# Logit differences by an adding DMA and a rounding on ScalarE, and spreads in two transfers

## What was changed

A difference is now made in three steps. SyncE copies the negated rows of logit 0 from `stage[2]` to a stage buffer by DMA; GpSimd issues a DMA that adds the rows of logit n from DRAM onto it; ScalarE rounds the sum to bf16 into `ring`. ScalarE also negates the rows of logit 0 in place, once for each block. Each spread is issued as two DMAs, one for each head. The order of issues follows, and in the short rounds the fourth product stands ahead of the second half of the selection.

```diff
@@ -238,15 +240,18 @@
 
 
 
-    def load_stage(e, d):
-
+    def copy_base(e, d):
+
+        e.wait_ge(neg_ok, d // 7 + 1)
         if d >= 2:
             e.wait_ge(diff_ok, d - 1)
-        e.dma_start(out=stage[:, d % 2, :], in_=ws_h[(d // 7) * 8 + d % 7 + 1]).then_inc(st_in[d % 2], 16)
+        e.dma_start(out=stage[:, d % 2, :], in_=stage[:, 2, :]).then_inc(cp_in[d % 2], 16)
 
     def load_base(e, oc):
-        if oc:
-            e.wait_ge(diff_ok, 7 * oc)
+
+        for d in (oc * 7 - 2, oc * 7 - 1):
+            if oc:
+                e.wait_ge(cp_in[d % 2], 16 * (d // 2 + 1))
         e.dma_start(out=stage[:, 2, :], in_=ws_h[oc * 8]).then_inc(base_in, 16)
 
     def spread(e, j):
@@ -254,8 +259,9 @@
         if j >= 2:
             e.wait_ge(p2_ok, j - 1)
         s, r = j // 16, 2 * (j % 16)
-        e.dma_start(out=abuf[:, j % 2, :],
-                    in_=scr_h[s, r:r + 2, :].unsqueeze(1).broadcast_to((2, 64, 2048))).then_inc(ab_in[j % 2], 16)
+        for head in range(2):
+            e.dma_start(out=abuf[64 * head:64 * head + 64, j % 2, :],
+                        in_=scr_h[s, r + head:r + head + 1, :].broadcast_to((64, 2048))).then_inc(ab_in[j % 2], 16)
 
     def store_weights(e, s):
         e.wait_ge(a_ok, s + 1)
@@ -287,23 +293,25 @@
             if t == 3:
                 e.dma_start(out=bt[:], in_=bt_h).then_inc(bt_in, 16)
         load_base(e, 0)
-        load_stage(e, 0)
-        load_stage(e, 1)
+        copy_base(e, 0)
+        copy_base(e, 1)
         store_weights(e, 0)
         for j in range(FIRST_FFN_UNIT + 2):
             spread(e, j)
-        load_stage(e, 2)
+        for d in range(2, 5):
+            copy_base(e, d)
         for rnd in range(NROUND):
             oc, p = rnd // 4, rnd % 4
-            if p < 2:
-                load_stage(e, oc * 7 + 2 * p + 3)
-                load_stage(e, oc * 7 + 2 * p + 4)
-            elif p == 2 and oc + 1 < NC:
-                load_stage(e, oc * 7 + 7)
-                load_base(e, oc + 1)
+            if p == 0:
+                copy_base(e, oc * 7 + 5)
+            elif p == 1:
+                copy_base(e, oc * 7 + 6)
+                if oc + 1 < NC:
+                    load_base(e, oc + 1)
+                    copy_base(e, oc * 7 + 7)
             elif oc + 1 < NC:
-                load_stage(e, oc * 7 + 8)
-                load_stage(e, oc * 7 + 9)
+                copy_base(e, oc * 7 + 2 * p + 4)
+                copy_base(e, oc * 7 + 2 * p + 5)
             if rnd == 0:
                 store_weights(e, 1)
             for j in ffn_units(rnd):
@@ -442,9 +450,9 @@
             product_5(r)
             product_7(r)
             product_3(r)
+            product_4(r)
             e.wait_ge(c11_ok, r + 1)
             select(oc, 1, 1, sB)
-            product_4(r)
 
         def long_round(oc, p):
             r = 4 * oc + p
@@ -593,6 +601,19 @@
             e.activation(Fg[:, oc, h * 1024:(h + 1) * 1024], Fg[:, oc, h * 1024:(h + 1) * 1024],
                          AF.Silu).then_inc(silu_ok, 1)
 
+        def negate_base(oc):
+            e.wait_ge(base_in, 16 * (oc + 1))
+            e.activation(stage[:, 2, :], stage[:, 2, :], AF.Identity, scale=-1.0).then_inc(neg_ok, 1)
+
+        def round_difference(d):
+
+            if d < 4:
+                e.wait_ge(qkv_pe, qkv_unit((20 + d) // 3, (20 + d) % 3, 3) + 1)
+            else:
+                e.wait_ge(sel_pe, sel_step((d - 4) // 7, (d - 4) % 7 + 1, 1))
+            e.wait_ge(st_in[d % 2], 16 * (d // 2 + 1))
+            e.copy(out=difference(d).rearrange("p k o -> p (k o)"), in_=stage[:, d % 2, :]).then_inc(diff_ok, 1)
+
         e.wait_ge(const_ok, 7)
         square_root(0)
         for t in range(4):
@@ -613,6 +634,10 @@
                     qkv_evict(c, comp, tb)
                     if c == 4 and comp == 0 and tb == 2:
                         exponential(0)
+                if c == 2 and comp == 0:
+                    negate_base(0)
+                if c == 7:
+                    round_difference(comp)
         e.wait_ge(bd_ok, 1)
         e.wait_ge(sc_pe, 32)
         for r in range(NROUND):
@@ -620,6 +645,8 @@
             snap_s1(r)
             if r == 0:
                 exponential(1)
+            if p < 3 or oc + 1 < NC:
+                round_difference(oc * 7 + (3, 4, 6, 8)[p])
             if p == 1 and oc:
                 gate(oc - 1, 0)
                 gate(oc - 1, 1)
@@ -628,9 +655,13 @@
             snap_u2(r)
             snap_s5(r)
             snap_u3(r)
+            if p == 1 or p and oc + 1 < NC:
+                round_difference(oc * 7 + (0, 5, 7, 9)[p])
+            evict_c21(r)
             if p == 0:
                 base_max(oc, 1)
-            evict_c21(r)
+            if p == 1 and oc + 1 < NC:
+                negate_base(oc + 1)
         gate(7, 0)
         gate(7, 1)
 
@@ -709,7 +740,7 @@
         def weigh_values(j, where):
 
             c, n = j // 4, j % 4
-            e.wait_ge(ab_in[j % 2], 16 * (j // 2 + 1))
+            e.wait_ge(ab_in[j % 2], 32 * (j // 2 + 1))
             e.wait_ge(qkv_out, qkv_unit(c, 2, 3) + 1)
             if j:
                 e.wait_ge(t1_ok, j)
@@ -908,17 +939,11 @@
             e.dma_start(out=weight(i).rearrange("p k o -> p (k o)"),
                         in_=w_h[i]).then_inc(w_in[home(i)], 16)
 
-        def make_difference(d):
-
-            oc, n = d // 7, d % 7 + 1
-            if d < 4:
-                e.wait_ge(qkv_pe, qkv_unit((20 + d) // 3, (20 + d) % 3, 3) + 1)
-            else:
-                e.wait_ge(sel_pe, sel_step((d - 4) // 7, (d - 4) % 7 + 1, 1))
-            e.wait_ge(base_in, 16 * (oc + 1))
-            e.wait_ge(st_in[d % 2], 16 * (d // 2 + 1))
-            e.tensor_tensor(out=difference(d).rearrange("p k o -> p (k o)"), in0=stage[:, d % 2, :],
-                            in1=stage[:, 2, :], op=ALU.subtract).then_inc(diff_ok, 1)
+        def add_rows(d):
+
+            e.wait_ge(cp_in[d % 2], 16 * (d // 2 + 1))
+            e.dma_start(out=stage[:, d % 2, :], in_=ws_h[(d // 7) * 8 + d % 7 + 1],
+                        accum_op=ALU.add).then_inc(st_in[d % 2], 16)
 
         e.memset(eps_t[:], 1e-5).then_inc(const_ok, 1)
         e.memset(ident[:], 0.0).then_inc(const_ok, 1)
@@ -939,17 +964,18 @@
         for i in range(24, 28):
             e.wait_ge(qkv_pe, qkv_unit((i - NRING) // 3, (i - NRING) % 3, 3) + 1)
             load_weight(i)
-        make_difference(0)
-        make_difference(1)
-        make_difference(2)
+        for d in range(4):
+            add_rows(d)
         for r in range(NROUND):
             oc, p = r // 4, r % 4
-            if p == 3:
-                if oc + 1 < NC:
-                    make_difference((oc + 1) * 7)
-            elif r:
-                make_difference(oc * 7 + 2 * p + 1)
-                make_difference(oc * 7 + 2 * p + 2)
+            if p == 0:
+                add_rows(oc * 7 + 4)
+                add_rows(oc * 7 + 5)
+            elif p == 1:
+                add_rows(oc * 7 + 6)
+            elif oc + 1 < NC:
+                add_rows(oc * 7 + 2 * p + 3)
+                add_rows(oc * 7 + 2 * p + 4)
             e.wait_ge(p4_pe, r + 1)
             load_weight(28 + 2 * r)
             load_weight(29 + 2 * r)
```

More of the change, by code:

```diff
@@ L170, in build_program @@
     w_in = [sem(f"w_in{i}") for i in range(NRING)]
+    cp_in = [sem("cp_in0"), sem("cp_in1")]
     st_in = [sem("st_in0"), sem("st_in1")]
     base_in = sem("base_in")
+    neg_ok = sem("neg_ok")
     diff_ok = sem("diff_ok")
```

## What the kernel has to compute

```python
# x: (4, 4096, 1024) float32
xn = layernorm(x)                                   # over the last axis
# attention over the FIRST axis (n = 4), batch 4096 tokens, 16 heads of 64
qkv = xn @ Wqkv.T + bqkv
scores = mask + scale * einsum('bnd,bmd->bnm', q, k)   # 4 x 4 per token and head
attn = softmax(scores)
s = (attn @ v) @ Wproj.T + bproj
# hard selection among 8 components
logits = (xn @ sel_w.T + sel_b).reshape(..., 1024, 8)
comp   = einsum('bsi,noi->bsno', xn, comp_w) + comp_b
f = comp[argmax over the 8 logits]                  # the mask's forward value is one-hot
out = x + s * silu(f)
```

## Baseline

| what | value |
|---|---|
| time of the kernel, median of 3 | 1183.58 us |
| profiled execution's own time; its span on core 6, the slowest | 1186.14 us; 1184.6 us |
| spans of the 8 cores | 1175.0 to 1184.6 us |
| busy PE / DVE / ACT / POOL | 1036.9 / 825.7 / 290.7 / 193.3 us |
| chain that ended last | PE 60%, DMA 19%, DVE 13%, issue 6% |
| of it, the DMA of the spreads (abuf<-scr) | 16% |

### One profiled run, no edit

The page is one execution under the profiler, slowest core; times in us unless marked ns, Lnnn a source line. Parts: engine busy times, 40 slices in busy tenths (PEclk is TensorE's granted clock), DMA queues, the critical chain, the costliest instruction groups (busy, mean ns, idle before and its releaser), DMA issues.

```text
span 1184.6 us, 14300 instructions; the slowest of 8 cores (1175.0 to 1184.6 us)
## 1 busy us (share of the span) xinstructions
PE 1036.9 (88%) x4768; PEld 463.1 (39%) x4864; DVE 825.7 (70%) x799; ACT 290.7 (25%) x325; POOL 193.3 (16%) x163
## 2 busy tenths in 40 slices
PE   3898981764999989988997998799899999999998
PEld 2442430221444434433443443344344444444443
DVE  5635224354787978788787779777877687677676
ACT  4642430211322231231223122221321321232100
POOL 1010000010211221232112111222211231112100
PEclk9998995977999999999999999899999999999999
DMA  9641231212241233234214313322321232222298
GB/s 246 166 63 18 39 74 53 72 53 81 68 132 36 72 94 84 44 101 112 64 33 118 100 36 78 95 77 56 87 72 36 54 88 72 54 54 72 30 280 276
DMA packets 35479, 101.94 MB, mean 86 GB/s; under 512 B 4560, under 2 KB 4688, under 8 KB 35408
## 3 DMA queue, kind: packets, MB, share of 16 engines
q1 hardware_dynamic: 21584, 75.85, 19.7%
q0 software_dynamic: 13824, 25.17, 14.0%
HBM read 117.52 MB, written 8.65 MB: 107 GB/s over the span
## 4 chain that ended last, share of the span: by engine, by line
PE 60%; DMA 19%; DVE 13%; issue 6%; ACT 1%; DVEq 1%; SPq 0%; POOL 0%; ACTq 0%; POOLq 0%
PE slot L360 26%; PE slot L378 22%; DMA abuf<-scr 16%; PE slot L338 8%; PE slot L487 5%; DVE Fg L718 3%; DVE Fg L722 2%; DMA stage<-ws 2%; DVE mask L803 2%; DVE Fg L818 1%; DVE P2q L718 1%; DVE Cb L772 1%; DVE Cb L758 1%; DMA xt<-x 1%; PE slot L349 0%
## 5 line engine op out<-in xcount | busy, mean ns | idle before, releaser
L360 PE MATMUL slot<-xnT,ring 128*128 128x512 bf16 x1760 | 410.4, 385 | 20.2 <-DVE Cb L758 18.6
L360 PEld LDWEIGHTS slot<-xnT,ring 128*128 128x128 bf16 x1792 | 176.9, 99 | 237.2 <-issue 31.6
L803 DVE SCALAR_TENSOR_TENSOR mask<-slot,bd,Mx 128x1024 uint16<-128x1024 f32 x96 | 122.9, 1280 | 107.3 <-PE slot L360 107.1
L338 PE MATMUL slot<-xnT,ring 128*128 128x512 bf16 x749 | 182.4, 397 | 9.8 <-DVE xnT L659 8.5
L908 POOL DMA_DIRECT2D ring<-w x96 | 52.9, 555 | 834.1 <-PE slot L378 624.6
L378 PE MATMUL slot<-Tx,comb 128*128 128x512 bf16 x753 | 173.8, 379 | 0.8
L818 DVE COPY_PREDICATED Fg<-mask,Cb 128x1024 bf16<-128x1024 uint16 x112 | 157.0, 1425 | 7.4 <-DVE Cb L772 4.1
L920 POOL TENSOR_TENSOR ring<-stage 128x1024 bf16<-128x1024 f32 x56 | 139.3, 2506 | 96.0 <-DMA stage<-ws 62.7
L378 PE MATMUL slot<-xnT,ring 128*128 128x512 bf16 x499 | 114.9, 379 | 11.9 <-ACT Cb L581 10.8
L338 PEld LDWEIGHTS slot<-xnT,ring 128*128 128x128 bf16 x768 | 74.3, 101 | 105.3 <-issue 30.2
L378 PEld LDWEIGHTS slot<-Tx,comb 128*128 128x128 bf16 x768 | 75.2, 98 | 90.6
(11 more groups left out here) (68 smaller groups left out, 720.4 us busy)
## 6 DMA issues: line engine op xcount, KB each, us to landing
stage<-ws SPq DMA_DIRECT2D x64, 512.0 KB, 4.9
ring<-w POOLq DMA_DIRECT2D x96, 256.0 KB, 5.0
abuf<-scr SPq DMA_DIRECT2D x32, 512.0 KB
xt<-x SPq DMA_DIRECT2D x16, 512.0 KB, 9.4
stage<-xf SPq DMA_DIRECT2D x16, 512.0 KB, 6.3
out<-Tx SPq DMA_DIRECT2D x16, 512.0 KB, 5.5
scr<-Aw SPq DMA_DIRECT2D x4, 32.0 KB, 2.0
scr<-Fg SPq DMA_DIRECT2D x4, 32.0 KB, 2.8
```

Source lines behind the costliest of these rows:

```text
L338: mm = e.matmul(qkv_bank(u), weight(i)[:, k, :], xnT[:, k, tb * 512:(tb + 1) * 512], start=(k == 0), stop=(k == KC - 1))
L360: mm = e.matmul(ps[:, q * 512:(q + 1) * 512], difference(d)[:, k, :], xnT[:, k, tok:tok + 512], start=(k == 0), stop=(k == KC - 1))
L803: e.scalar_tensor_tensor(out=mask[:, h, :], in0=ps[:], scalar=bd[:, col:col + 1], in1=Mx[:, h, :], op0=ALU.add, op1=ALU.is_gt).then_inc(ma ...
```

## Expected

The prediction took the kernel to be bound, where the change acts, by the spread transfers on two of 16 DMA engines. 1183.6 - 65 - 6 - 12 + 6 gave about 1106, with a little more slack 1103 us, range 1082 to 1130.

## On the chip

Run time went down by 10.1%.

The changed kernel took 1063.78 us (median of 4, 1063.19 to 1063.99) against 1183.58 us; the ratio is 0.8987, 95% interval 0.8969 to 0.9005. Every time in this document is a median over executions in which both dies ran at their usual clock; the others (up to 1344.37 us for the kernel before) are left out. In the profiled execution all eight spans fell to between 1058.0 and 1062.0 us, at a granted clock of 0.995 to 0.997.

The account below looks back on a forecast made before the run.

Parts of the forecast that it names:

- main cause: Attention spreads use two of 16 DMA engines; one transfer per head, 64 rows outermost, should use all and remove 65 us.
- The start: From about 165 us, before the rounds: TensorE's 65 us of waits for products go, plus 6 us for three slow restarts.
- The rounds: Faster spreads and GpSimd's 139.3 us of subtractions gone should help DVE: perhaps 12 us saved over all rounds.
- The order in the short rounds: Short rounds: the reordered fourth product costs under 1 us a short round.
- The charge at the first round: Around round 0, third and fourth differences and the second store of weights queue up: 6 us charged.
- the 5 forecast: Differences: the copy and the adding DMA, in sequence, take about 5 us each if like the stage load.
- The way to the other side: Every round: adding DMAs well over 14 us stall ScalarE before snapshots, ending near 1210 us; slower given 0.07.

## Afterwards

### Why the prediction was wrong, though its main cause was right

The kernel went from 1183.6 to 1063.8 us; the forecast was 1103, with a range from 1082 to 1130. The main cause of the gain is the split of each spread (the copy of the attention weights to the partitions) by head: put alone into the kernel before, it gave 1094.5 us, 89 of the 120. The new way of making the differences brought a further 20 to 22 us and the order in the short rounds 9 to 11, each taken from ratios with the other present or absent.

**The start: right, and sized within 2 us.** The forecast said that a spread with an outer dimension of two uses two of 16 DMA engines, that DVE and through it TensorE wait for that, and that 65 us of waits and 6 us of slow restarts would go. The rounds began 72.8 us earlier, and 70.6 with the split alone. The cause was tested: with the spread cut by columns instead, two transfers with two outer rows each, DMA stayed at 51 GB/s and a share of 0.13 and the kernel took 1192.2 us; cut by head, with 64 outer rows, the same stretch ran at a share of 0.67. The Trainium skill (DMA: Bandwidth & Descriptors, Why a DMA increments its semaphore by 16 and not by 1) states the rule behind this: a transfer uses the largest number of engines, up to 16, that divides the slowest dimension above one of both its sides. By it 2 rows give two engines and 64 rows sixteen; the shares agree with the first, and no run here counts the engines of the second. One transfer with both heads and a larger outermost dimension was not run.

**The rounds: the term that failed.** The forecast read TensorE's idle time in the rounds (23.7 us of 300 between 531 and 831 us, then 7.4 of 295), took "perhaps 12 us over all rounds" of it, as a guess at what DVE would gain, and charged 6 us for a queue near the first round. It named the causes, faster spreads and GpSimd without its subtractions, and sized them wrong: the rounds got 52.8 us shorter. Three things were mis-sized:

- Idle time was taken as the whole of the loss, though at the start slow restarts had been counted beside it. TensorE's waits in the rounds were 42.1 us, all of which went, and the matmuls after a wait ran slowly: 16 took 5.26 us after a 3.71 us wait, instead of 3.62. That time is counted as busy, and only the clock of 0.97 in that stretch showed it. Taking only a part of it had no row behind it: the waits had three releasers (VectorE's block sums, ScalarE's snapshots, its eviction of the fourth product), and the change acts on each.
- Faster spreads act in the rounds too. DVE waited 18.2 us for them there, in front of its block sums, the additions that free the result memory TensorE needs. With the spreads by head alone, the rounds from the first snapshot (ScalarE's copy of a product out of that memory) to the last took 776.9 us instead of 800.4.
- GpSimd's subtractions cost TensorE time through DVE. With the spreads and both orders but the subtractions kept, the kernel took 1087.2 us; DVE spent 88.7 us on the 20 products of weights and v in the rounds, against 62.7 in the changed kernel, and five waits of TensorE for snapshots, 12.7 us together, remained, which the new differences removed. The Trainium skill (SBUF — State Buffer, SBUF: two separate sides) says that an instruction of DVE with two SBUF inputs and one of GpSimd that reads SBUF exclude each other on a shared pair of ports. The trace agrees in kind: the last step of such a product, with two SBUF inputs, averaged 987 ns in that kernel and 692 in the changed one, while its compares, of which one input lies in PSUM, took 1280 ns before the change and 1281 after. That the lock and not the moved waits is the whole of the 20 to 22 us was not isolated by a run.

**The order in the short rounds: wrong sign.** The change issues the fourth product ahead of the second half of the selection, and evicts it ahead of the second base maximum. The forecast priced this at a cost of "under 1 us a short round" and left it out of its sum. It saved 1.5: a short round went from 20.5 to 19.0 us. TensorE's next product needs the slot of the fourth product, and the eviction of it, 1.1 us on ScalarE, was exposed 1.36 us a round; with the product ahead of 16 other matmuls it is hidden. The wait stood in the trace of the kernel before, as 10.8 us in 8 waits. It needs ScalarE's order as well: with the split and TensorE's order alone the kernel took 1109.2 us, slower than the 1094.5 of the split with neither.

**The charge at the first round: not needed.** The forecast charged 6 us for differences that queue up there. The roundings ran ahead as planned: ScalarE waited 0.6 us for adding transfers in the whole kernel, though these took 7.1 us to land at the median and not the 5 forecast. The copy took 3.8.

**The way to the other side: not here, but close by.** The forecast feared late differences that stall ScalarE ahead of its snapshots. In the changed kernel it doesn't happen. With each spread again one transfer, it does: a copy took 25.7 us to land behind spreads, TensorE waited for snapshots up to 10.4 us, and the kernel took 1201.7 us, 1.5% more than before any change. Taken against that kernel, the split is worth 138 us and not 89: the parts of the change aren't independent, and the new differences, which that kernel has together with the new order, pay only beside the split.

### What to carry to other kernels

A flat DMA rate over a stretch, here 53 GB/s at a share of 0.13, points to the number of engines: look at the outermost dimension of that transfer before its size, since two transfers with the same outer dimension did nothing. Size a wait from its releaser and add the slow matmuls behind it; when the change removes every releaser in a stage, the estimate is the distance to the undisturbed round, not a share of the idle time. The last blocks of the kernel before showed it, 25.9 us for a long round and 20.5 for a short one; 23 and 8 of these make 759.7 us against its 800.4 between the first and the last of the 32 rounds, 40.7 us to gain and not 12. With the new differences and spreads in the old orders these rounds took 758.8. The order gave the rest, by hiding a wait that stood in those 20.5 us too. When two engines hand a buffer to each other, a new order has to be given to both.

### What the runs showed of the hardware that was not expected

- A transfer with two outer rows (a DMA share of 0.13, two engines' worth) can hold up wide ones issued behind it: a 512 KB copy within SBUF issued behind two such spreads landed after 25.7 us, 3.9 us being the median in that kernel.
- DMA bandwidth wasn't short in the rounds: the new differences raised the traffic from 101.94 to 131.31 MB over a shorter span, and TensorE's waits in the rounds still went to nothing. In the projection, at a DMA share of 0.98, the loads landed later than before (9.1 us instead of 6.3) and that stage grew by 3 us.
- An adding DMA of 512 KB in float32, issued by GpSimd, landed after 7.1 us at the median, a plain copy from SBUF to SBUF after 3.8.
- Two steps of DVE on SBUF data took 5.77 us under two subtractions of GpSimd, and 1.92 without.
